# Cross-attention masked by GpSimd behind the exponential, in place of mask products in the key-major scores

## The chip, the core and the metric

The kernel runs on one core of a Trainium2 chip. Its engines work side by side, each through its own list of instructions in the written order: TensorE (PE, matrix products into PSUM), VectorE (DVE), ScalarE (ACT), GpSimd (POOL) and SyncE (SP, which issues transfers). They wait for each other by semaphores. The metric is the time of one execution on the device in microseconds (us).

## The reference, cut to what matters

One decoder layer over 32 sequences of 128 tokens with 256 channels: retention, cross-attention against a context, and a mixture of experts, each followed by a layer norm. The cross-attention has 16 heads of 16 channels and, though it looks into another tensor, a causal mask:

```
q = split(querys, Wq);  k = split(keys, Wk);  v = split(values, Wv)
scores = einsum('bhqd,bhkd->bhqk', q, k) * scale
scores = where(causal[None, None], scores, -inf)
weights = softmax(scores, axis=-1)
attn = einsum('bhqk,bhkd->bhqd', weights, v)
return attn.transpose(0, 2, 1, 3).reshape(B, T, D) @ Wo.T + bo
```

## The kernel before, in words

The first stage goes through the 32 sequences in steps, and each engine has a function `step(k)` that lists what it does in step k. The steps are a software pipeline: in step k an engine works on the retention of sequence k, on the first half of the cross-attention of k-1, the second half of k-2, the second norm of k-3 and the routing of k-4. Even and odd steps list the same pieces in different order. The second stage sends 256-row slots through the experts; between the two lies a `drain`, in which the last sequences finish while slot 0 is under way.

The scores of the cross-attention are computed twice. `max_scores` (PE) computes them with queries on the partitions, adds a mask by 16 small products, and VectorE takes the row maximum (`att_max`). The maxima are turned, split into two parts and copied into `max_rows` by ScalarE. `att_scores` (PE) then computes the scores with keys on the partitions: 8 products of one 32-row tile each (L673, two matmul records to a product), 16 products that add -1e30 at the masked places (L678), and 4 products that subtract the maximum of each query (L682). The four 32-row tiles r write to four PSUM banks `ps_s[r]`. ScalarE's `att_exp` (L1051) takes the exponential of each bank into `att_p[:, r, :]`, 128 keys by 4 heads x 128 queries. `att_values` (PE, L694) waits for all four and multiplies them with the values; a column of ones in the values gives the sums of the softmax.

On GpSimd, `step` holds one-column powers for the norms (`gn_rstd` L1676 to L1679, `rstd` L1697), two 128x256 additions (`xb_` L1669, `x1_bo_` L1703), the shares of the two chosen experts (`shares`) and the indirect transfers that send a sequence's rows to their experts (`send`). Steps 20 to 27 also hold a subtraction of 128x512 for the first expert's weights (L1753).

The names that the rows below use: `bank` is any PSUM bank, `l2var` and `l2rstd` are the variance and its inverse root for the second norm of k-3, `gm` holds the moments of the retention's group norm of k, `xb` the residual of k with a bias added.

Of the kernel before, what the change touches and what calls it, by code (L numbers as in the profile page):

```python
# [6 lines left out]
B, T, C = 32, 128, 256  # L7
# [5 lines left out]
TW = 32  # L13
NT = P // TW
PAIR = TW // HD
HPT = NCH * PAIR
# [47 lines left out]
def decoder_kernel(nc, x, turned, kv_blocks, w_qkv, gn_scale, gn_shift, wq_t, wk_t, wv_t, wo_t, bo,  # L64
# [3 lines left out]
    ALU, ACT, AX = mybir.AluOpType, mybir.ActivationFunctionType, mybir.AxisListType  # L68
# [3 lines left out]
    with ctx:  # L72
# [6 lines left out]
        def ab(name, shape, dt=f32):  # L79
            return attention.enter_context(nc.sbuf_tensor(name, shape, dt))  # L80

        def sem(name):
            return ctx.enter_context(nc.semaphore(name))
# [52 lines left out]
        rows_s = [bits[:, (6 + b) * P:(7 + b) * P] for b in range(NT)]  # L136
        above, below = bits[:, 10 * P:10 * P + TW], bits[:, 10 * P + TW:10 * P + 2 * TW]
# [38 lines left out]
        att_p = ab("att_p", [P, NT, HPT * T])  # L176
# [90 lines left out]
        def ps_out(g, half):  # L267
# [5 lines left out]
            w_high w_split xc_high xc_split got_bias prep_k k_out prep_q q_out prep_v v_out prep_kx kx_out  # L273
            ret_scores ret_decayed ret_done y_sums gn_mean gn_moments gn_chain gn_rstd y_back xb_done y_centred
            ln1_chain ln1_var ln1_rstd x1_done x1_bo_done x1_T x1_T_out qx qx_out
            max_scores att_maxed max_twice max_T max_hi_out max_split max_out att_scores att_exp att_done o_out o_turned
            rden_done att_norm att_back att_back_out att_proj
            ln2_chain ln2_var ln2_rstd x2_done x2_again x2_T x2_T_out logits lg_out
            top_chain gap_done picked ranked rank_read put_chain placed share_chain shared
# [4 lines left out]
        s = {k: sem(k) for k in names}  # L284
# [14 lines left out]
        def count(eng, e):  # L299

            return eng.value_load(tab_i[0:1, 0, e:e + 1], min_val=1, max_val=N_TOK // SLOT)
# [9 lines left out]
        def first(c, k):  # L311

            return c.n < k
# [5 lines left out]
        def run(stage, c, *more):  # L319
            if c.exists():  # L320
                stage(c, *more)
# [15 lines left out]
        def apart(eng):  # L337

            eng.sem_inc(s["passed"], 1)
# [161 lines left out]
        def _(pe):  # L501
            mm, tr = nc.tensor.matmul, nc.tensor.transpose

            def tile(r):
                return slice(r * TW, (r + 1) * TW)
# [124 lines left out]
            def columns(r, b):  # L630
                return ps_s[r][:, :].rearrange("p (h s) -> p h s", s=T)[:, :, tile(b)]
# [34 lines left out]
            def att_scores(c):  # L666

                for k in range(NCH):
                    at = slice(k * PAIR * T, (k + 1) * PAIR * T)
                    for r in range(NT):  # L670
                        if k == 0 and (c.n + 2 < B):
                            pe.wait_ge(s["ret_decayed"], 4 * (c.n + 2) + r + 1)
                        mm(ps_s[r][:, at], kxT[c.n // 2 % 2][tile(r), k, c.n % 2 * T:(c.n % 2 + 1) * T],  # L673
                           qx_own[c.r % 2][tile(r), k, :, :].rearrange("p j t -> p (j t)"),
                           start=(k == 0), stop=False)
                for b in range(NT):
                    for r in range(NT):
                        mm(columns(r, b), rows_s[b][tile(r), :],  # L678
                           below[tile(r), :].unsqueeze(1).to_broadcast([TW, HPT, TW]), start=False, stop=False)
                pe.wait_ge(s["max_out"], c.n + 1)  # L680
                for r in range(NT):
                    mm(ps_s[r][:, :], ones_f[tile(r), :], max_rows[tile(r), :, :].rearrange("p i t -> p (i t)"),  # L682
                       start=False, stop=True).then_inc(s["att_scores"], 1)

            def att_values(c):

                pe.wait_ge(s["att_exp"], 4 * (c.n + 1))
                if c.n + 2 < B:
                    pe.wait_ge(s["gn_moments"], c.n + 3)
                for i in range(HPT):  # L690
                    at = slice(i * T, (i + 1) * T)
                    for r in range(NT):
                        h = (i // PAIR * NT + r) * PAIR + i % PAIR
                        last = mm(ps_y[tile(r), at], v_att[c.n % 3][:, h, :], att_p[:, r, at],  # L694
                                  start=(i == 0), stop=(i == HPT - 1))
                last.then_inc(s["att_done"], 1)
# [196 lines left out]
            def drain():  # L893
# [6 lines left out]
                fc0(2)  # L900
                att_proj(At(B - 3))
                att_scores(At(B - 2))
                rank(At(B - 4))
                pe.wait_ge(s["qx_out"], B)
# [757 lines left out]
        def _(pool):  # L1662
            G = nc.gpsimd

            def xb_(c):
                pool.wait_ge(s_load[c.r], 16 * (c.g + 1))
                if not first(c, 1):
                    pool.wait_ge(s["ln1_chain"], LN1 * (c.n - 1) + 1)
                G.tensor_tensor(xb[:, :], x_t[c.r][:, :], gnb[:, :], ALU.add).then_inc(s["xb_done"], 1)  # L1669
# [11 lines left out]
            def shares(c):  # L1681

                row1, row2 = x2_row[c.r]
                pool.wait_ge(s["gap_done"], c.n + 1)
                ch = Chain(pool, s["share_chain"], SHARE * c.n)
                ch.link(G.tensor_tensor(gap_e[:, :], base_e, gap[:, :], ALU.pow))
                ch.link(G.tensor_tensor(gap_s[:, :], gap_e[:, :], one_c, ALU.add))
                ch.link(G.tensor_tensor(row1[:, C:C + 1], gap_s[:, :], minus_one, ALU.pow))
                G.tensor_tensor(row2[:, C:C + 1], gap_e[:, :], row1[:, C:C + 1], ALU.mult)
                G.tensor_tensor(row1[:, C + 1:C + 2], tok[:, :], one_c, ALU.mult)  # L1690
                ch.link(G.tensor_tensor(row2[:, C + 1:C + 2], tok[:, :], one_c, ALU.mult))
                G.tensor_tensor(tok[:, :], tok[:, :], t_c, ALU.add).then_inc(s["shared"], 1)
                pool.wait_ge(s["shared"], c.n + 1)

            def rstd(c, out_ap, var_ap, wait, done):
                pool.wait_ge(s[wait], c.n + 1)
                G.tensor_tensor(out_ap, var_ap, half_neg[:, 0:1], ALU.pow).then_inc(s[done], 1)  # L1697
# [7 lines left out]
            def send(c):  # L1705
                pool.wait_ge(s["placed"], c.n + 1)
                apart(pool)
                pool.wait_ge(s["x2_again"], c.n + 1)
                apart(pool)
                for k in range(2):  # L1710
                    G.indirect_dma_start(sent_flat, bass.IndirectOffsetOnAxis(pos[c.r][:, k:k + 1], 0),  # L1711
                                         x2_row[c.r][k][:, :], None).then_inc(s_sent[c.r], 16)
# [12 lines left out]
            def drain():  # L1725

                rstd(At(B - 3), l2rstd[:, :], l2var[:, :], "ln2_var", "ln2_rstd")
                shares(At(B - 4))
                send(At(B - 4))
                shares(At(B - 3))  # L1730
                rstd(At(B - 2), l2rstd[:, :], l2var[:, :], "ln2_var", "ln2_rstd")
                send(At(B - 3))
                shares(At(B - 2))
                for r in range(4):
                    pool.wait_ge(s_total[r], 16 * len(range(r, EARLY_SEQ, 4)))
                add(0, 0)
                rstd(At(B - 1), l2rstd[:, :], l2var[:, :], "ln2_var", "ln2_rstd")
                send(At(B - 2))
                add(1, 0)
                shares(At(B - 1))  # L1740
                send(At(B - 1))
                pool.wait_ge(s["tab_ready"], 1)
                slots.extend(count(pool, e) for e in range(E))
                for g in range(2, EARLY):
                    add(g, 0)
# [13 lines left out]
            def step(k):  # L1759
                if k % 2 == 0:  # L1760
                    run(rstd, At(k - 3), l2rstd[:, :], l2var[:, :], "ln2_var", "ln2_rstd")
                    run(xb_, At(k))
                    run(gn_rstd, At(k))
                    run(shares, At(k - 4))
                    run(rstd, At(k), l1rstd[:, :], l1var[:, :], "ln1_var", "ln1_rstd")
                    run(x1_bo_, At(k))
                    run(send, At(k - 4))
                else:
                    run(xb_, At(k))
                    run(rstd, At(k - 3), l2rstd[:, :], l2var[:, :], "ln2_var", "ln2_rstd")  # L1770
                    run(gn_rstd, At(k))
                    run(shares, At(k - 4))
                    run(rstd, At(k), l1rstd[:, :], l1var[:, :], "ln1_var", "ln1_rstd")
                    run(x1_bo_, At(k))
                    run(send, At(k - 4))
                if SPLIT <= k < SPLIT + HC // SPLITS:
                    for j in range(SPLITS):
                        first_low(SPLITS * (k - SPLIT) + j)
# [111 lines left out]
```

## Time and profile before

| what | value |
|---|---|
| three runs | 985.74, 986.08, 988.63 us (median 986.08) |
| span of the profiled execution | 984.6 us |
| busy in it: PE, DVE, ACT, POOL | 923.6, 663.6, 607.6, 381.9 us |
| attention stage, without drain | to about 490 us |

The profile records one execution. Its span is the time from its first to its last instruction; the runs include a little more around it. Busy time of PE is modelled at the ends of matmuls, since they overlap, so that a busy PE is not a PE at its peak.

### The profile page before, as it was taken

How to read it: one execution, taken by the hardware profiler on the slowest of the kernel's cores; microseconds unless marked ns; L12 is line 12 of the kernel's file. 1: busy time of each engine (PE TensorE's matmuls, PEld its weight loads, DVE VectorE, ACT ScalarE, POOL GpSimd, SP SyncE). 2: the span in 40 equal slices, each digit the busy share in tenths (PEclk: the TensorE clock that was granted, in tenths of full speed). 3: DMA queues.
4: the chain of work that ended last, by engine and by line, in shares of the span. 5: the costliest groups of instructions: out<-in, count | busy, mean ns of one | idle time of the engine just before them, and what ended most of it. 6: DMA issues, size and time to landing. Idle time of an engine off the chain costs nothing.

```text
span 984.6 us, 29858 instructions
## 1 busy us (share of the span) xinstructions
PE 923.6 (94%) x10845; PEld 821.1 (83%) x10845; DVE 663.6 (67%) x1977; ACT 607.6 (62%) x1531; POOL 381.9 (39%) x639
## 2 busy tenths in 40 slices
PE   6899999999999999999987999999999999999950
PEld 4788888888888888888777999999999999999950
DVE  4577787777877877877744677575755775665536
ACT  4556656656556666666556566576765675665536
POOL 0224554555544656555524422222222223222223
PEclk9999999999999999999989999999999999999985
DMA  8111141111111111113012552523434433523228
GB/s 280 50 34 57 61 142 45 56 56 66 56 46 44 63 59 61 51 54 110 29 34 50 120 139 44 139 45 67 120 57 130 100 83 57 131 43 48 43 48 325
DMA packets 57361, 79.90 MB, mean 81 GB/s; under 512 B 5728, under 2 KB 46048, under 8 KB 57120
## 3 DMA queue, kind: packets, MB, share of 16 engines
q1 hardware_dynamic: 41504, 58.50, 18.1%
q0 software_dynamic: 13536, 18.16, 10.6%
q10 hardware_dynamic: 2208, 1.73, 0.6%
q8 instruction: 70, 1.15, 0.5%
q14 instruction: 43, 0.35, 0.1%
HBM read 52.10 MB, written 29.71 MB: 83 GB/s over the span
## 4 chain that ended last, share of the span: by engine, by line
PE 79%; ACT 7%; DVE 5%; issue 4%; DMA 2%; SPq 1%; POOL 1%; ACTq 0%; another core or an unknown queue 0%; DVEq 0%; POOLq 0%
PE bank L828 16%; PE bank L842 11%; PE bank L511 11%; PE bank L844 5%; PE bank L647 4%; PE bank L673 4%; PE bank L573 3%; PE bank L718 3%; PE bank L694 3%; PE bank L626 3%; PE bank L598 3%; PE bank L593 2%; ACT h_f L1171 2%; PE bank L732 2%; ACT last_out L1243 1%
## 5 line engine op out<-in xcount | busy, mean ns | idle before, releaser
L828 PE MATMUL bank<-xs_hi,w_both 128*128 128x256 f32 x1152 | 242.2, 287 | 1.3 <-DVE xs_lo L1471 0.8
L1165 ACT ACTIVATE h_parts<-bank,bfc_s 128x256 fp32r<-128x256 f32 x288 | 139.9, 486 | 154.6 <-PE bank L828 150.5
L1721 POOL DMA_INDIRECT residual_sum<-y_w,meta_i x72 | 114.6, 1591 | 299.6 <-DVE y_w L1543 275.7
L1501 DVE TENSOR_TENSOR h_parts<-h_f,h_parts 128x256 fp32r<-128x256 f32 x288 | 121.4, 426 | 140.2 <-ACT h_f L1171 136.6
L842 PE MATMUL bank<-w_both,h_parts 128*128 128x512 f32 x544 | 200.0, 398 | 1.1 <-DVE h_parts L1501 1.1
L828 PEld LDWEIGHTS bank<-xs_hi,w_both 128*128 128x128 f32 x1152 | 191.5, 190 | 9.4 <-issue 1.6
L828 PE MATMUL bank<-xs_lo,w_both 128*128 128x256 f32 x576 | 162.9, 283 | 0.0
L844 PE MATMUL bank<-w_both,h_parts 128*128 128x256 f32 x544 | 153.1, 281 | 0.0
L1171 ACT ACTIVATE h_f<-bank,bfc_s 128x256 f32<-128x256 f32 x288 | 139.4, 484 | 3.9 <-DVE h_parts L1501 3.4
L842 PEld LDWEIGHTS bank<-w_both,h_parts 128*128 128x128 f32 x544 | 102.5, 188 | 20.0 <-DVE h_parts L1501 4.0
L828 PEld LDWEIGHTS bank<-xs_lo,w_both 128*128 128x128 f32 x576 | 109.7, 191 | 0.0
L844 PEld LDWEIGHTS bank<-w_both,h_parts 128*128 128x128 f32 x544 | 102.7, 189 | 0.0
L1273 DVE TENSOR_REDUCE row_max<-bank 128x4 f32<-128x512 f32 x128 | 79.4, 682 | 5.5 <-PE bank L651 5.5
L1268 DVE TENSOR_TENSOR ret_p<-bank,decay 128x512 f32<-128x512 f32 x128 | 79.3, 682 | 1.6 <-PE bank L573 1.6
L1051 ACT ACTIVATE att_p<-bank 128x512 f32<-128x512 f32 x128 | 66.1, 602 | 18.9 <-PE bank L682 18.7
L1711 POOL DMA_INDIRECT sent_rows<-x_row,pos x64 | 64.1, 1001 | 22.2 <-issue 14.5
L647 PE MATMUL bank<-kxT,qx_own 32*128 32x128 f32 x1024 | 45.0, 287 | 0.0
L673 PE MATMUL bank<-qx_own,kxT 32*128 32x256 f32 x512 | 44.4, 401 | 0.0
L511 PE MATMUL bank<-h_parts,wqk_hi 128*128 128x256 f32 x128 | 39.2, 306 | 4.5 <-DVE xc_lo L1260 3.8
L647 PEld LDWEIGHTS bank<-kxT,qx_own 32*128 32x128 f32 x1024 | 36.2, 185 | 6.1 <-issue 3.0
L1015 ACT ACTIVATE v_ret<-bank 128x256 f32<-128x256 f32 x32 | 12.3, 384 | 46.6 <-PE bank L511 46.6
L511 PE MATMUL bank<-wv_hi,h_parts 128*128 128x256 f32 x128 | 38.8, 303 | 2.1 <-ACT q_own L1003 2.0
(186 smaller groups left out, 2138.2 us busy)
## 6 DMA issues: line engine op xcount, KB each, us to landing
rows<-sent_rows SPq DMA_DIRECT2D x37, 258.0 KB
xc_raw<-in_turned SPq DMA_DIRECT2D x32, 256.0 KB, 3.0
w_raw<-in_w_fc SPq DMA_DIRECT2D x8, 1024.0 KB
w_raw<-in_w_proj SPq DMA_DIRECT2D x8, 1024.0 KB
x_t<-in_x SPq DMA_DIRECT2D x32, 128.0 KB, 2.2
residual_sum<-x_row SPq DMA_DIRECT2D x32, 128.0 KB, 1.7
last_in<-residual_sum SPq DMA_DIRECT2D x7, 512.0 KB, 7.8
result<-last_out SPq DMA_DIRECT2D x7, 512.0 KB, 2.7
```

The source lines that it names most:

```text
L511: last = mm(to, left, right, start=(n == 0), stop=(n == len(passes) - 1))
L647: mm(ps_s[r][:, at], qx_own[c.r % 2][tile(r), k, j, :], kxT[c.n // 2 % 2][tile(r), k, c.n % 2 * T:(c.n % 2 + 1) * T], start=(k == 0 and j ...
L673: mm(ps_s[r][:, at], kxT[c.n // 2 % 2][tile(r), k, c.n % 2 * T:(c.n % 2 + 1) * T], qx_own[c.r % 2][tile(r), k, :, :].rearrange("p j t -> p ...
L828: last = mm(ps_h(g, j), w[:, at:at + P], v[:, k, :], start=(n == 0), stop=(n == 3 * NCH - 1))
L842: mm(ps_sum[half][:, :], h_hi[j % 4][:, cols], w[:, :, at:at + C], start=(j == 0), stop=False)
L844: last = mm(to, h_lo[j % 4][:, cols], w[:, 0, at:at + C], start=False, stop=(j == HC - 1))
L1165: A(h_hi[j % 4][:, :], ps_h(g, j), ACT.Gelu_apprx_tanh, bias=bias)
L1171: A(h_f[j % 2][:, :], ps_h(g, j), ACT.Gelu_apprx_tanh, bias=bias)\
L1268: V.tensor_tensor(ret_p[:, r, :], ps_s[r][:, :], decay[:, r, :], ALU.mult)\
L1273: V.reduce_max(row_max[:, r, 0:HPT], ps_s[r][:, :].rearrange("p (h s) -> p h s", s=T), AX.X)\
L1501: V.tensor_tensor(h_lo[j % 4][:, :], h_f[j % 2][:, :], h_hi[j % 4][:, :].bitcast(f32), ALU.subtract).then_inc(s["h_split"], 1)
L1721: G.indirect_dma_start(total, bass.IndirectOffsetOnAxis(meta_i[:, half:half + 1], 0), y_w[:, half, :], None, compute_op=ALU.add)\
```

## The change

The 16 mask products leave `att_scores`. In their place GpSimd zeroes the masked places of `att_p` behind the exponential: four selections (`affine_select`) for a sequence, each over 128x512, which keep an element where query minus key is at least 0 and write 0 elsewhere. `att_values` waits for the selections in place of the exponentials. The masks of `max_scores` stay, and so do the constants, the exponentials and every other engine's list. In even steps GpSimd takes up the selections behind `rstd` and ahead of `xb_`, in odd steps behind `rstd` and ahead of `gn_rstd`; in the drain they stand behind `rstd` of the sequence before.

```
@@ att_scores (PE)
-                for b in range(NT):
-                    for r in range(NT):
-                        mm(columns(r, b), rows_s[b][tile(r), :],
-                           below[tile(r), :].unsqueeze(1).to_broadcast([TW, HPT, TW]), start=False, stop=False)
                 pe.wait_ge(s["max_out"], c.n + 1)
@@ att_values (PE)
-                pe.wait_ge(s["att_exp"], 4 * (c.n + 1))
+                pe.wait_ge(s["att_masked"], 4 * (c.n + 1))
@@ GpSimd
+            no_weight = pool.to_reg(0.0)
+
+            def att_mask(c):
+
+                for r in range(NT):
+                    pool.wait_ge(s["att_exp"], 4 * c.n + r + 1)
+                    G.affine_select(out=att_p[:, r, :], in_=att_p[:, r, :], pattern=[[0, HPT], [1, T]], base=0,
+                                    channel_multiplier=-1, compare_op=ALU.is_ge, fill=no_weight)\
+                        .then_inc(s["att_masked"], 1)
@@ drain (GpSimd)
                 rstd(At(B - 3), l2rstd[:, :], l2var[:, :], "ln2_var", "ln2_rstd")
+                att_mask(At(B - 2))
                 shares(At(B - 4))
...
                 rstd(At(B - 2), l2rstd[:, :], l2var[:, :], "ln2_var", "ln2_rstd")
+                att_mask(At(B - 1))
                 send(At(B - 3))
@@ step (GpSimd)
                 if k % 2 == 0:
                     run(rstd, At(k - 3), l2rstd[:, :], l2var[:, :], "ln2_var", "ln2_rstd")
+                    run(att_mask, At(k - 2))
                     run(xb_, At(k))
...
                 else:
                     run(xb_, At(k))
                     run(rstd, At(k - 3), l2rstd[:, :], l2var[:, :], "ln2_var", "ln2_rstd")
+                    run(att_mask, At(k - 2))
                     run(gn_rstd, At(k))
```

PE's list in an even step (k = 4), before, from the projection of the queries to the retention's values. L673 are the scores, L678 the mask products, L682 the subtraction of the maximum:

```order
L626 MATMUL bank<-x1T,wq_s 128x128 x4
L718 MATMUL bank<-wo_s,attT 128x256 x2
L673 MATMUL bank<-qx_own,kxT 128x256 x8
L678 MATMUL bank<-bits 128x4x32 x16
L682 MATMUL bank<-max_rows,ones_f 128x512 x4
L593 MATMUL bank<-qkT,kvb 32x128 x4
L598 MATMUL bank<-ret_p,v_ret 32x128 x8
```

The same place in the changed kernel, where L678 is now the subtraction of the maximum:

```order
L626 MATMUL bank<-x1T,wq_s 128x128 x4
L714 MATMUL bank<-wo_s,attT 128x256 x2
L673 MATMUL bank<-qx_own,kxT 128x256 x8
L678 MATMUL bank<-max_rows,ones_f 128x512 x4
L593 MATMUL bank<-qkT,kvb 32x128 x4
L598 MATMUL bank<-ret_p,v_ret 32x128 x8
```

The 16 mask products are gone, and nothing else has moved on PE.

GpSimd's list at the start of the same step, before, with the semaphores that each instruction waits for:

```order
L1697 TENSOR_TENSOR l2rstd<-l2var,small 128x1 [waits ln2_var]
L1669 TENSOR_TENSOR xb<-x_t,gnb 128x256 [waits ln1_chain,loaded0]
L1676 TENSOR_TENSOR gmsq<-gm 128x1 [waits gn_moments]
L1677 TENSOR_TENSOR gvar<-gm,gmsq 128x1 [waits gn_chain]
L1678 TENSOR_TENSOR gvar<-gvar,small 128x1 [waits gn_chain]
L1679 TENSOR_TENSOR grstd<-gvar,small 128x1 [waits gn_chain]
```

And in the changed kernel:

```order
L1703 TENSOR_TENSOR l2rstd<-l2var,small 128x1 [waits ln2_var]
L1667 AFFINE_SELECT att_p<-att_p 128x512 [waits att_exp] x4
L1675 TENSOR_TENSOR xb<-x_t,gnb 128x256 [waits ln1_chain,loaded0]
L1682 TENSOR_TENSOR gmsq<-gm 128x1 [waits gn_moments]
L1683 TENSOR_TENSOR gvar<-gm,gmsq 128x1 [waits gn_chain]
L1684 TENSOR_TENSOR gvar<-gvar,small 128x1 [waits gn_chain]
L1685 TENSOR_TENSOR grstd<-gvar,small 128x1 [waits gn_chain]
```

Four selections now stand between l2rstd and xb, each with a wait for its exponential; what follows keeps its order.

## Rows read from the trace of the kernel before

**Rows 1.** The page: span, and busy time (share of span) of each engine.

```profile
span 984.6 us, 29858 instructions
...
PE 923.6 (94%) x10845; PEld 821.1 (83%) x10845; DVE 663.6 (67%) x1977; ACT 607.6 (62%) x1531; POOL 381.9 (39%) x639
```

**Rows 2.** Busy time by stretches of the span, in us.

```profile
core 0: us, PE busy (x) PEld busy (x) DVE busy (x) ACT busy (x) POOL busy (x), PEclk, DMA share, GB/s
...
200.00:300.00 100.00, 100.00 (x1588) 86.32 (x1588) 78.77 (x244) 62.22 (x169) 53.33 (x118) 1.00 0.18 58
300.00:400.00 100.00, 100.00 (x1644) 86.24 (x1646) 77.65 (x238) 65.83 (x176) 56.62 (x121) 1.00 0.16 54
```

**Rows 3.** PE's group of the mask products: count, busy us, mean ns.

```profile
L678 PE MATMUL bank<-bits 32*128 32x128 bf16 x512 | 20.4, 215 | 0.0
```

**Rows 4.** Timeline of PE, even step: start us, us, instruction.

```profile
314.23 1.15 PE L673 MATMUL bank<-qx_own,kxT 32*128 32x256 f32 x15
...
315.22 0.37 PE L673 MATMUL bank<-qx_own,kxT 32*128 32x256 f32 x1
...
315.63 0.47 PE L682 MATMUL bank<-max_rows,ones_f 32*128 32x512 f32 x1
...
320.21 0.54 PE L694 MATMUL bank<-att_p,v_att 128*32 128x128 f32 x12
```

**Rows 5.** Timeline of PE, an odd step and the drain.

```profile
305.03 0.40 PE L651 MATMUL bank<-bits 32*128 32x128 bf16 x16
305.36 0.44 PE L726 MATMUL bank<-small,x_row 128*128 128x128 f32 x2
305.73 0.53 PE L694 MATMUL bank<-att_p,v_att 128*32 128x128 f32 x12
...
497.99 0.40 PE L678 MATMUL bank<-bits 32*128 32x128 bf16 x16
498.18 0.49 PE L682 MATMUL bank<-max_rows,ones_f 32*128 32x512 f32 x4
```

**Rows 6.** Timeline of ScalarE: the exponentials of an odd and an even step.

```profile
300.49 2.07 ACT L1051 ACTIVATE att_p<-bank 128x512 f32<-128x512 f32 x4 [0.29 <-PE bank L682]
...
315.98 2.06 ACT L1051 ACTIVATE att_p<-bank 128x512 f32<-128x512 f32 x4 [0.91 <-PE bank L682]
```

**Rows 7.** Timeline of POOL, even step; in brackets the idle time ahead and its releaser.

```profile
316.42 0.57 POOL L1697 TENSOR_TENSOR l2rstd<-l2var,small 128x1 f32<-128x1 f32 x1 [2.50 <-DVE l2var L1339]
316.97 0.72 POOL L1669 TENSOR_TENSOR xb<-x_t,gnb 128x256 f32<-128x256 f32 x1
320.06 0.19 POOL L1676 TENSOR_TENSOR gmsq<-gm 128x1 f32<-128x1 f32 x1 [2.38 <-DVE gm L1289]
...
325.10 0.55 POOL L1697 TENSOR_TENSOR l1rstd<-l1var,small 128x1 f32<-128x1 f32 x1 [1.19 <-DVE l1var L1313]
```

**Rows 8.** Timeline of POOL, odd step.

```profile
300.31 0.57 POOL L1697 TENSOR_TENSOR l2rstd<-l2var,small 128x1 f32<-128x1 f32 x1
304.11 0.19 POOL L1676 TENSOR_TENSOR gmsq<-gm 128x1 f32<-128x1 f32 x1 [3.23 <-DVE gm L1289]
```

**Rows 9.** POOL's groups by line: count, busy us, mean ns of one.

```profile
L1669 POOL TENSOR_TENSOR xb<-x_t,gnb 128x256 f32<-128x256 f32 x32 | 23.3, 729 | 0.4
...
L1753 POOL TENSOR_TENSOR w_both<-w_raw,w_both 128x512 fp32r<-128x512 f32 x8 | 10.3, 1282 | 0.2
...
L1676 POOL TENSOR_TENSOR gmsq<-gm 128x1 f32<-128x1 f32 x32 | 6.2, 193 | 86.2 <-DVE gm L1289 86.2
```

**Rows 10.** Timeline of VectorE, even step, where it reads grstd.

```profile
323.11 0.48 DVE L1304 SCALAR_TENSOR_TENSOR x_pre<-y_c,grstd,xb 128x256 f32<-128x256 f32 x1
```

**Rows 11.** Timelines of ScalarE and PE in the drain, last sequence.

```profile
518.16 1.28 ACT L1051 ACT_TABLE_LOAD   x1
519.45 2.07 ACT L1051 ACTIVATE att_p<-bank 128x512 f32<-128x512 f32 x4
...
521.57 1.08 PE L694 MATMUL bank<-att_p,v_att 128*32 128x128 f32 x32 [1.31 <-ACT att_p L1051]
...
525.20 0.39 PE L828 MATMUL bank<-xs_hi,w_both 128*128 128x256 f32 x1 [0.80 <-DVE xs_lo L1471]
```

More of the change, by code:

```diff
@@ L275, in decoder_kernel @@
             ln1_chain ln1_var ln1_rstd x1_done x1_bo_done x1_T x1_T_out qx qx_out
-            max_scores att_maxed max_twice max_T max_hi_out max_split max_out att_scores att_exp att_done o_out o_turned
+            max_scores att_maxed max_twice max_T max_hi_out max_split max_out att_scores att_exp att_masked att_done o_out o_turned
             rden_done att_norm att_back att_back_out att_proj
```

## The prediction

> **What bounds the kernel now.** I read first the page's busy times, then busy time by stretches. TensorE (PE) is busy for 94% of the span, GpSimd (POOL) for 39% [rows 1]. The change touches only the attention stage, which runs to about 490 us and a little into the slots behind it, so the stretches matter more than the mean: from 200 to 300 and from 300 to 400 us PE is busy for 100.00 of 100 us, VectorE for about 78, ScalarE for 62 to 66, POOL for 53 to 57 [rows 2]. PE takes its instructions in the written order and waits for nobody there, so a step of this stage is as long as PE's list. The ends of matmuls are modelled, so I take costs from one start to the next. Whatever is taken off PE's list shortens the step, and whatever makes PE wait in the middle lengthens it. POOL has room on average. What counts is where its new work falls: between the exponential and the products with the values.
>
> **What the change removes.** 16 mask products for each of 32 sequences, 512 matmuls [rows 3]. Their 214 ns each don't add up, since four row tiles run side by side: in the first scores of the drain, where nothing disturbs the block, the first mask product starts at 497.99 and the first product behind the block at 498.18, 0.19 us for all 16 [rows 5]. The same 16 products in the other scores (L651), with the change to the next kind of matmul, take 305.03 to 305.36, 0.33 us [rows 5]. In an even step the block also hides a little of the late fourth row tile (the last L673 starts at 315.22, the last L682 at 315.63, 0.41 us later) [rows 4], which leaves the price between those two. I take 0.2, nearest the undisturbed block; bounds 0.19 and 0.33. The loop holds 30 of these blocks (sequences 0 to 29): 30 x 0.2 = 6.0 us off PE's list (5.7 to 9.9). The two in the drain I count at nothing, as PE waits for others there anyway [rows 11].
>
> **What it adds.** Four selections of 128x512 fp32 on POOL per sequence. None stands in the trace. The nearest row above is a POOL subtraction of the same 128x512 with two inputs, 1282 ns (L1753); 128x256 takes 729 and 128x1 takes 193 [rows 9], so a two-input operation costs about 0.19 us and (1282 - 193)/511 = 2.13 ns an element. A selection reads one tensor, not two. If reading is what a POOL element costs, half the slope stays: 0.19 + 512 x 1.07 ns = 0.73 us. That is my lower bound, 1.28 my upper one. I call the price of one X and take 0.73, because the rows say that cost goes with what is streamed; nothing in them shows what forming an index, comparing and choosing costs, so the choice is weak and the range has to carry it. Independent POOL instructions start about 0.05 us before the reported end of the one ahead (l2rstd 316.42 + 0.57, xb at 316.97) [rows 7], so four take 4X - 0.15.
>
> The Trainium skill (GPSIMD Engine Reference, sections Specifications and Performance pitfalls) gives compare-and-select loops 1.03 cycles an element when unrolled by two and 2.03 when not, at 1.2 GHz. With 0.19 us of start that would be an estimate of 0.63 or 1.06 us; by the first the sum below is about -5, by the second about +15 us. No run here shows which.
>
> **Even steps.** The exponentials start at 315.98 [rows 6]. POOL is not free then: l2rstd stands ahead of the masks and ends at 316.99, as it waits for VectorE's l2var [rows 7]. That wait does not move with the 0.2 us, since the removed block lies behind it. Masks start at 317.04 and end at 317.04 + 4X - 0.15; 0.1 us for the signal. PE comes to the values at 320.21 [rows 4], with the change at 320.01. PE then waits 4X - 3.02, which is -0.1, nothing, at X = 0.73, and binds from X = 0.755. So at my price the masks just fit: the first four exponentials, ret_values and max_scores are the cover. Without cover, each 0.1 us of X costs 0.4 us in each of 15 even steps, and everything behind att_values in PE's list (logits, prep_v, o_turn, max_turn, the next step) moves with it.
>
> **Odd steps.** l2rstd ends at 300.88, the first exponential at 300.49 + about 0.6 - 0.2 [rows 6, 8]. Masks start at 300.94; the values come at 305.73, then 305.53 [rows 5]. The wait is 4X - 4.64: 1.7 us of room at 0.73, binding from 1.16.
>
> **What queues behind the masks on POOL.** In even steps xb and the gn_rstd chain: masks end at 319.8, xb at 320.5, so gmsq starts 0.5 us late against 320.06, and grstd is ready at 321.9 where VectorE asks for it at 323.11 [rows 7, 10]. Shares follow; l1rstd, which feeds the transposition of x1, sat idle 1.19 us for VectorE [rows 7], so 0.5 us is hidden. In odd steps gmsq had been idle 3.23 us [rows 8], and the masks (300.94 to 303.7) fill just that hole. If X grew to 1, gn_rstd would be late in even steps too, but PE would wait at the values by then and give that time back.
>
> **The drain.** The last sequence has no cover. Its exponentials start at 519.45 behind a table load, and PE sits idle for 1.31 us until they are done, at 521.57 [rows 11]. Masks begin at 520.1 (first exponential + 0.6 + 0.05) and end at 520.1 + 4X - 0.15 + 0.1, which makes the values 4X - 1.52 later: 1.4 us at 0.73. turn_rows(1) stands behind them in PE's list, and slot 1 already starts with a wait of 0.80 us for the split of those rows [rows 11], so I count it in full. The sequence before it has its exponentials and values in cover like an odd step.
>
> **Sum.** -6.0 + 15 x max(0, 4X - 3.02) + 15 x max(0, 4X - 4.64) + (4X - 1.52). At X = 0.73: -6.0 + 0 + 0 + 1.4 = -4.6 us. The profiled execution has a span of 984.6 [rows 1] and the three runs have a median of 986.08, 1.5 more, which I leave as it is: 986.08 - 4.6 = 981.5.
>
> **Rivals.**
> 1. The selection is dearer than its cover, so the wait of PE for att_masked in the even steps takes the place of the products: slower. The sum changes sign at X = 0.82. Halfway between my bounds, X = 1.0, it is -6.0 + 14.7 + 0 + 2.5 = +11.2, 997.3; at the full two-input price, 1.28, it is -6.0 + 31.5 + 7.2 + 3.6 = +36.3, 1022.4. For it: the only row of this size is at 1.28, and l2rstd delays the masks exactly where the room is short. Against it: that row reads twice as much. Chance 0.41, half of it above X = 1.06, where the sum is +15. The Trainium skill's figure without unrolling would land at that point.
> 2. Nothing that can be measured: either X lies between 0.78 and 0.87, where waits eat what the products gave (sum within 3 us), or the 0.2 us does not shorten the step, because the fourth row tile waits for VectorE's ret_decay (the late L673 at 315.22 [rows 4]) and the ones product behind it starts no earlier. Then +1.4 from the drain alone: about 987.5. Against the second: the exponentials are released by that ones product, and 0.41 us lie between the two. Chance 0.15.
> 3. The gain is larger, 0.33 us a block, with X near 0.63: -9.9 + 1.0 = -8.9, 977.2. It shares the side of my forecast. Chance 0.08.
>
> **How the numbers follow.** 0.3% of 986, 3 us, is what a measurement of this kernel can tell from no change. My forecast, X below 0.78 at 0.2 us a block, has 0.36, and with the third case faster has 0.44; the same 0.15; slower 0.41. The forecast's own range is 979 to 983. Since the sign hangs on X, the range reaches into the first rival up to +16 us and down to the third: 977.5 to 1002, which leaves out about 2 in 10, nearly all of it above.
>
> **What would show it.** Right: selections of about 0.7 us, PE busy for 100.00 of 100 us between 200 and 400 us, no wait of att_values for POOL in the loop, a step shorter by 0.2 us in even and odd alike, and in the drain a wait of the last values for the mask, longer by about 1.4 us. Wrong: a selection of 0.9 us or more with a wait of PE at the values in every even step (4X - 3.02 long) and none in the odd ones, or steps as long as before without such waits, which would mean that the removed products were never on the path. The step most likely to fail is the price of one selection.

## The result and the profile after

The changed kernel takes 983.37 us (median of 20 runs, 981.83 to 985.67) beside 986.00 for the kernel before (20 runs on the same chips): a ratio of 0.9979 [0.9969, 0.9988]. That is 2.1 us off 986. The interval leaves 1 out, so it is a gain, but it is below the 3 us that the prediction called telling, and less than half of the 4.6 us that it forecast.

The page of the changed kernel, span and busy times, answers to [rows 1]:

```profile
span 981.6 us, 28963 instructions
...
PE 920.4 (94%) x10333; PEld 813.8 (83%) x10333; DVE 687.0 (70%) x1977; ACT 607.2 (62%) x1531; POOL 463.8 (47%) x767
```

PE is 3 us less busy and POOL 82 us more, since the products left the one and the selections came to the other. VectorE, to which the change gave nothing to do, is 23 us busier with the same 1977 instructions. So some of its instructions take longer, and the prediction has no term for that.

Busy time by stretches, as in [rows 2]:

```profile
core 0: us, PE busy (x) PEld busy (x) DVE busy (x) ACT busy (x) POOL busy (x), PEclk, DMA share, GB/s
...
200.00:300.00 100.00, 100.00 (x1527) 85.77 (x1518) 84.18 (x247) 63.83 (x173) 70.81 (x144) 1.00 0.19 60
300.00:400.00 100.00, 98.18 (x1497) 82.92 (x1496) 84.00 (x236) 64.73 (x173) 71.92 (x146) 1.00 0.16 52
```

PE still waits for nobody from 200 to 300 us, but has 1.8 us of holes from 300 to 400. That second stretch is where steps 20 to 27 put the subtraction `first_low` (L1753 before, L1761 now) into POOL's list.

To measure the loop alone I take ScalarE's copy of the attention output, `att_o`, once a step, from the first one in a profile to the twenty-ninth, 28 steps. Before:

```profile
51.33 0.60 ACT L1055 ACTIVATE att_o<-bank 128x512 f32<-128x512 f32 x1 [2.50 <-PE bank L694]
...
471.56 0.60 ACT L1055 ACTIVATE att_o<-bank 128x512 f32<-128x512 f32 x1 [0.66 <-PE bank L694]
```

That is 420.23 us. After:

```profile
53.76 0.60 ACT L1051 ACTIVATE att_o<-bank 128x512 f32<-128x512 f32 x1 [2.49 <-PE bank L690]
...
471.28 0.60 ACT L1051 ACTIVATE att_o<-bank 128x512 f32<-128x512 f32 x1 [0.66 <-PE bank L690]
```

417.52 us, 2.7 less. The lengths of single steps say where it came from. Ordinary steps took 15.66 and 14.37 us in turn before and take 15.38 and 14.10 now: 0.26 to 0.29 less in each of the first 18. But the eight steps that hold `first_low` take 15.61, 15.40, 15.55, 15.07, 15.53, 15.06, 15.54 and 15.07: each second one is longer than before by 0.7 to 1.0 us, and the others keep only 0.05 to 0.13 of their gain. The two steps behind them gain 0.31 and 0.09. (The start, up to the first of these points, also differs, by 2.4 us; see the end of this document.)

**The even step**, which the prediction saw as the tight one, on POOL and PE (compare [rows 7] and [rows 4]):

```profile
start us, us, engine line op out<-in xcount [idle before <-releaser]
314.13 0.57 POOL L1703 TENSOR_TENSOR l2rstd<-l2var,small 128x1 f32<-128x1 f32 x1 [2.50 <-DVE l2var L1335]
314.68 2.39 POOL L1667 TENSOR_SCALAR_AFFINE_SELECT att_p<-att_p 128x512 f32<-128x512 f32 x4
317.05 0.76 POOL L1675 TENSOR_TENSOR xb<-x_t,gnb 128x256 f32<-128x256 f32 x1
317.76 0.19 POOL L1682 TENSOR_TENSOR gmsq<-gm 128x1 f32<-128x1 f32 x1
...
317.65 1.08 PE L690 MATMUL bank<-att_p,v_att 128*32 128x128 f32 x32
```

Four selections take 2.39 us, 0.60 from one start to the next. They end at 317.07, and PE takes up the values at 317.65 without a wait. The selection is cheaper than its forecast of 0.73 and below its lower bound, and the cover holds.

**The odd step with `first_low`** is where the time is lost. POOL and VectorE of the changed kernel:

```profile
326.97 1.29 POOL L1761 TENSOR_TENSOR w_both<-w_raw,w_both 128x512 fp32r<-128x512 f32 x1
328.20 0.73 POOL L1675 TENSOR_TENSOR xb<-x_t,gnb 128x256 f32<-128x256 f32 x1
328.90 0.56 POOL L1703 TENSOR_TENSOR l2rstd<-l2var,small 128x1 f32<-128x1 f32 x1
329.44 2.44 POOL L1667 TENSOR_SCALAR_AFFINE_SELECT att_p<-att_p 128x512 f32<-128x512 f32 x4
...
329.50 1.90 DVE L1343 TENSOR_SCALAR x_row<-x_pre,l2mv,l2rstd 128x256 f32<-128x256 f32 x1 [1.73 <-POOL l2rstd L1703]
331.32 1.11 DVE L1256 TENSOR_TENSOR xc_lo<-xc_raw,h_parts 128x512 fp32r<-128x512 f32 x1
```

and VectorE of the kernel before at the same place:

```profile
332.10 0.41 DVE L1347 TENSOR_SCALAR x_row<-x_pre,l2mv,l2rstd 128x256 f32<-128x256 f32 x1 [1.74 <-POOL l2rstd L1697]
332.43 0.69 DVE L1260 TENSOR_TENSOR xc_lo<-xc_raw,h_parts 128x512 fp32r<-128x512 f32 x1
```

`first_low` makes l2rstd late, in both kernels by the same amount (VectorE idles 1.73 and 1.74 us for it). In the changed kernel l2rstd also opens POOL's way to four selections. Their exponentials began 1.75 us earlier (they run from 327.69 to 329.75), so that no selection waits for one, and the first starts 0.06 us ahead of VectorE's `x_row`. `x_row` then takes 1.90 us in place of 0.41, and `xc_lo` behind it 1.11 in place of 0.69: VectorE comes out of the two 1.9 us late. In ordinary odd steps the pair is delayed by 0.7 us only, which VectorE's slack absorbs:

```profile
298.84 2.89 POOL L1667 TENSOR_SCALAR_AFFINE_SELECT att_p<-att_p 128x512 f32<-128x512 f32 x4
...
298.90 0.72 DVE L1343 TENSOR_SCALAR x_row<-x_pre,l2mv,l2rstd 128x256 f32<-128x256 f32 x1 [0.68 <-POOL l2rstd L1703]
299.55 1.11 DVE L1256 TENSOR_TENSOR xc_lo<-xc_raw,h_parts 128x512 fp32r<-128x512 f32 x1
```

There too `x_row` starts 0.06 us behind the first selection, so the common start alone does not make the long wait. What differs in the rows is that the exponentials began only 0.71 us before the selections (298.13 to 300.20), so that the later ones are still running. Whether that is what lets `x_row` in earlier was not tested.

Where it reaches PE is seen at its weight loads, which come ahead of each product. The waits of PEld in the stretch with `first_low`, 315 to 440 us, for these releasers:

```profile
engine line waited for: us in total, times, longest us
...
PEld bank L664 <- DVE row_max L1275: 1.8, 4, 0.4
...
PEld bank L690 <- POOL att_p L1667: 1.4, 3, 0.9
...
PEld bank L722 <- DVE x_row L1343: 0.7, 3, 0.2
```

Together 3.9 us. (The rows left out hold waits that were there before, such as 2.7 us for att_n.) The wait for att_p is the even step with `first_low`, where POOL is late itself. There `first_low` and `xc_lo` lie on each other (`xc_lo` takes 1.45 us there before the change too), l2var and so l2rstd come late, and the selections end when PE is already waiting:

```profile
342.05 1.28 POOL L1761 TENSOR_TENSOR w_both<-w_raw,w_both 128x512 fp32r<-128x512 f32 x1
345.63 0.57 POOL L1703 TENSOR_TENSOR l2rstd<-l2var,small 128x1 f32<-128x1 f32 x1 [2.30 <-DVE l2var L1335]
346.17 2.44 POOL L1667 TENSOR_SCALAR_AFFINE_SELECT att_p<-att_p 128x512 f32<-128x512 f32 x4
...
342.44 1.45 DVE L1256 TENSOR_TENSOR xc_lo<-xc_raw,h_parts 128x512 fp32r<-128x512 f32 x1
345.39 0.15 DVE L1335 TENSOR_SCALAR l2var<-l2mv 128x1 f32<-128x1 f32 x1
...
348.67 1.08 PE L690 MATMUL bank<-att_p,v_att 128*32 128x128 f32 x32 [0.62 <-POOL att_p L1667]
```

**The drain.** The last sequence's exponentials, selections and values (compare [rows 11]):

```profile
515.75 2.06 ACT L1047 ACTIVATE att_p<-bank 128x512 f32<-128x512 f32 x4
516.42 2.40 POOL L1667 TENSOR_SCALAR_AFFINE_SELECT att_p<-att_p 128x512 f32<-128x512 f32 x4 [2.17 <-ACT att_p L1047]
518.87 1.08 PE L690 MATMUL bank<-att_p,v_att 128*32 128x128 f32 x32 [2.29 <-POOL att_p L1667]
```

The values start 3.12 us behind the first exponential, against 2.12 before (519.45 to 521.57 in [rows 11]): the selections cost 1.0 us at this place.

### The profile page after: what moved, and what is told of

Its sections match the earlier page's. It is cut to its first block, busy times and chain, and to the rows that moved or that the text cites. A ratio compares the mean times of both kernels' runs of the same rounds, so it can differ in the third digit from the quotient of the medians.

```text
span 981.6 us, 28963 instructions
## 1 busy us (share of the span) xinstructions
PE 920.4 (94%) x10333; PEld 813.8 (83%) x10333; DVE 687.0 (70%) x1977; ACT 607.2 (62%) x1531; POOL 463.8 (47%) x767
## 3 DMA queue, kind: packets, MB, share of 16 engines
q0 software_dynamic: 13536, 18.16, 10.8%
q10 hardware_dynamic: 2208, 1.73, 0.6%
## 4 chain that ended last, share of the span: by engine, by line
PE 70%; DVE 11%; ACT 7%; issue 6%; POOL 3%; DMA 2%; ACTq 0%; DVEq 0%; SPq 0%; POOLq 0%
PE bank L824 16%; PE bank L838 11%; PE bank L511 9%; PE bank L840 5%; PE bank L673 3%; PE bank L647 3%; PE bank L573 3%; PE bank L714 2%; PE bank L626 2%; PE bank L690 2%; PE bank L598 2%; DVE row_max L1269 2%; ACT h_f L1167 2%; PE bank L593 1%; ACT last_out L1239 1%
## 5 line engine op out<-in xcount | busy, mean ns | idle before, releaser
L1667 POOL TENSOR_SCALAR_AFFINE_SELECT att_p<-att_p 128x512 f32<-128x512 f32 x128 | 82.2, 671 | 6.4 <-ACT att_p L1047 6.3
L1047 ACT ACTIVATE att_p<-bank 128x512 f32<-128x512 f32 x128 | 66.1, 603 | 10.8 <-PE bank L678 10.8
L673 PE MATMUL bank<-qx_own,kxT 32*128 32x256 f32 x512 | 44.8, 401 | 0.0
L1703 POOL TENSOR_TENSOR l2rstd<-l2var,small 128x1 f32<-128x1 f32 x32 | 18.1, 565 | 49.1 <-DVE l2var L1335 48.4
```

What stands on the lines that cost most here:

```text
L1667: G.affine_select(out=att_p[:, r, :], in_=att_p[:, r, :], pattern=[[0, HPT], [1, T]], base=0, channel_multiplier=-1, compare_op=ALU.is_ge, ...
```

## The experiments

The theory: the products give 0.27 us a step, and the steps with `first_low` give most of it back, because there POOL's selections meet VectorE's `x_row`, which then holds up PE through row_max and x_row. Its rivals: PE is held there by the selections' own lateness alone, with VectorE's longer instructions hidden; or the products gave less than they seem, and the loss is work that merely moved.

**No mask at all.** `att_mask` leaves POOL's lists, and the values wait for the exponentials. The cross-attention is not masked, so the routing behind it is other than the reference's, and only the attention stage is compared.

```
-                pe.wait_ge(s["att_masked"], 4 * (c.n + 1))
+                pe.wait_ge(s["att_exp"], 4 * (c.n + 1))
...
-                    run(att_mask, At(k - 2))
```

> The products are gone and no selection takes their place, so the cross-attention looks at all keys; other tokens may choose other experts, and only the attention stage is to be compared. All theories: 0.27 us off every step of the stage, from step 3 to step 28, so about 7 us by step 28 against the kernel before. My theory (the selections hold VectorE up in steps 20 to 27): steps 21 to 28 lose nothing here, and VectorE's x_row stays at 0.41 us in all of them. Rival (those steps lose their gain for another reason, such as the clock or the weights' split itself): steps 21 to 28 are again as long as before.

Measured: one run of 978.37, span 976.3. `att_o` goes from 53.39 to 465.73:

```profile
53.39 0.60 ACT L1051 ACTIVATE att_o<-bank 128x512 f32<-128x512 f32 x1 [2.50 <-PE bank L690]
...
465.73 0.60 ACT L1051 ACTIVATE att_o<-bank 128x512 f32<-128x512 f32 x1 [0.66 <-PE bank L690]
```

412.34 us, 7.9 less than before, and every step is shorter by 0.26 to 0.30 (one by 0.34), those with `first_low` too (15.38 and 14.10). `x_row` takes 0.41 us in all of those steps but one (0.58). So the products were on the path everywhere, and the selections take 5.2 us of 7.9 back in the loop (417.52 less 412.34), 4.9 of it in the eight steps. The rival that the products gave less is out.

**Both masks.** The products are put back, and the selections stay.

```
+                for b in range(NT):
+                    for r in range(NT):
+                        mm(columns(r, b), rows_s[b][tile(r), :],
+                           below[tile(r), :].unsqueeze(1).to_broadcast([TW, HPT, TW]), start=False, stop=False)
```

> The changed kernel with the 16 products put back, so that the scores are masked twice and the values wait for the selections: the cost of the selections alone. My theory: ordinary steps are as long as before (the selections fit), steps 21 to 28 lose about 4 us in all, the drain about 1 us: 986 + 5 = 991 us. Rival (the selections cost nothing, and only 0.2 us a step was gained): 986 to 987.

Measured: 990.47 (6 runs) beside 985.32, ratio 1.0048 [1.0032, 1.0063]. The loop takes 423.34, 3.1 more than before; 3.0 of it lies in the steps with `first_low`, where 14.38 becomes 15.40, 14.99, 15.06 and 15.06. The drain again has its 3.11 us. 3.1 + 1.0 = 4.1, against 4.7 by the ratio (3.2 to 6.2). The selections alone cost, and where the first theory says; with the longer steps that the products make, they cost 3.1 in place of 5.2.

**The selections of odd steps behind x_row.** POOL waits until VectorE's normalised row (`x_row`) of that step is done. That takes the collision away and makes POOL later.

```
-            def att_mask(c):
+            def att_mask(c, after_x2=False):
 
+                if after_x2 and c.n >= 1:
+                    pool.wait_ge(s["x2_done"], c.n)
...
-                    run(att_mask, At(k - 2))
+                    run(att_mask, At(k - 2), True)
```

> The changed kernel, but in odd steps the selections wait for VectorE's x_row of the same step. My theory (in the odd steps among 20 to 27 the selections start with l2rstd and keep VectorE's x_row from SBUF for 1.5 us): x_row falls from 1.90 to about 0.41 us there, the waits of PE for row_max go, and 1.5 to 2.5 us come back: about 981. Rival (POOL simply has too much to do in these steps): the selections end later, PE waits longer, 983.4 or more.

Measured: 981.97 (6 runs), ratio 0.9959 [0.9942, 0.9975]. The odd step with `first_low`, POOL and VectorE:

```profile
328.02 0.56 POOL L1705 TENSOR_TENSOR l2rstd<-l2var,small 128x1 f32<-128x1 f32 x1
329.10 2.78 POOL L1669 TENSOR_SCALAR_AFFINE_SELECT att_p<-att_p 128x512 f32<-128x512 f32 x4 [0.53 <-DVE x_row L1343]
...
328.62 0.42 DVE L1343 TENSOR_SCALAR x_row<-x_pre,l2mv,l2rstd 128x256 f32<-128x256 f32 x1 [1.74 <-POOL l2rstd L1705]
328.94 0.69 DVE L1256 TENSOR_TENSOR xc_lo<-xc_raw,h_parts 128x512 fp32r<-128x512 f32 x1
```

The selections start 0.5 us later, and `x_row` is back at 0.42. `xc_lo` now starts ahead of them and is back at 0.69; it is the first selection that takes longer, 1.02 us. So the experiment takes away both delays of VectorE, and does not tell the one from the other. PEld's waits for row_max are gone, those for x_row fall from 0.7 to 0.4 us, and those for the selections grow from 1.4 to 1.8:

```profile
PEld bank L690 <- POOL att_p L1669: 1.8, 5, 0.8
...
PEld bank L722 <- DVE x_row L1343: 0.4, 2, 0.2
```

The loop takes 413.91: 3.6 of the 5.2 us are won back by making POOL wait longer (2.0 by the two ratios, where 1.5 to 2.5 were expected). That speaks for the collision, and against the rival by which the selections' lateness alone is the cause. The rest, 1.6, lies for the most part in that lateness in even steps: the four of them with `first_low` take 14.71, 14.37, 14.35 and 14.37, where 14.10 would be had.

**first_low where POOL has room.** It leaves the end of steps 20 to 27 and goes behind `gn_rstd` in the odd steps 13 to 27; ScalarE's half of that split goes to the odd steps 11 to 25, so that its data are there.

```
+                    if k in range(LOW_FROM, LOW_FROM + 2 * HC, 2):
+                        first_low((k - LOW_FROM) // 2)
...
-                if SPLIT <= k < SPLIT + HC // SPLITS:
-                    for j in range(SPLITS):
-                        first_low(SPLITS * (k - SPLIT) + j)
```

> The changed kernel, but POOL's eight subtractions for the first expert's weights stand behind gn_rstd in the odd steps 13 to 27 (where VectorE reads PSUM) and no longer at the end of steps 20 to 27; ScalarE's eight copies for them stand in the odd steps 11 to 25. Both theories of the lost gain (VectorE kept from SBUF, or POOL overloaded in those steps): l2rstd is no longer late, x_row falls from 1.90 to 0.7 to 0.8 us, every step keeps its 0.27 us, and 4 to 5 us come back: 978.5 to 979.5. Rival (the loss does not come from these subtractions): 983.4.

Measured: 978.24 (6 runs), ratio 0.9925 [0.991, 0.994]. Busy time by stretches:

```profile
200.00:300.00 100.00, 100.00 (x1520) 85.79 (x1513) 84.17 (x246) 65.37 (x176) 74.63 (x148) 1.00 0.19 60
300.00:400.00 100.00, 100.00 (x1524) 85.99 (x1522) 83.22 (x247) 65.72 (x179) 75.02 (x147) 1.00 0.16 54
```

PE has no hole left, with POOL and VectorE as busy as in the changed kernel or more. The loop takes 412.42, the same as with no mask at all. `x_row` still takes 0.77 us on average, but nobody is late by it. The whole loss in the loop hung on where `first_low` and its split stood, ahead of l2rstd.

**The same move in the kernel before**, to see whether it is a gain by itself.

```
+                    if k in range(LOW_FROM, LOW_FROM + 2 * HC, 2):
+                        first_low((k - LOW_FROM) // 2)
```

> The kernel before, with its products and without selections, but with POOL's eight subtractions moved into the gap of the odd steps. My theory: they cost PE nothing where they stood, so moving them gives nothing: 985 to 986. Rival (they were a cost before already, and the gain of the move has nothing to do with the selections): 981 to 982.

Measured: 984.60 (12 runs) beside 985.48, ratio 0.9989 [0.9978, 1.0]; the loop takes 420.20, as before. Without selections, `first_low` costs nothing where it stood. The move pays only together with the change.

**The last sequence by products.** On top of the move, sequence 31 keeps its mask products, its selections go, and its values wait for the exponentials.

```
+                if c.n == B - 1:
+                    for b in range(NT):
...
-                pe.wait_ge(s["att_masked"], 4 * (c.n + 1))
+                pe.wait_ge(s["att_exp" if c.n == B - 1 else "att_masked"], 4 * (c.n + 1))
```

> The kernel of the run before with POOL's subtractions moved into the gap of the odd steps, and the last sequence of all masked by the 16 products again, so that its values wait for the exponentials alone. My theory: the selections of that sequence cost the drain about 1.0 us (3.12 us from its first exponential to its values, where 2.12 were before), and this comes back: 977.2. Rival (the drain hides it behind the wait for the rows of slot 1): 978.2, the same as without.

Measured: 977.25 (7 runs, 975.42 to 981.52) beside 985.48, ratio 0.9906 [0.989, 0.9922], the fastest kernel here. The drain:

```profile
512.07 2.06 ACT L1054 ACTIVATE att_p<-bank 128x512 f32<-128x512 f32 x4
...
514.19 1.94 PE L697 MATMUL bank<-att_p,v_att 128*32 128x128 f32 x32 [1.31 <-ACT att_p L1054]
```

2.12 us from the first exponential to the values, as before: the 1.0 us at the values is shown in the trace. The times do not show it, since the two versions ran on different chips and their intervals overlap. Whether the 1.0 us goes on to slot 1 is hidden in this pair by TensorE's granted clock: slot 1's products start 7.50 us behind the first exponential with the selections (clock 0.63 from the values to slot 1) and 7.45 us without them (0.50). The run with the selections behind x_row has the same 0.50 there as this one:

```profile
512.69 2.06 ACT L1047 ACTIVATE att_p<-bank 128x512 f32<-128x512 f32 x4
515.81 1.94 PE L690 MATMUL bank<-att_p,v_att 128*32 128x128 f32 x32 [2.29 <-POOL att_p L1669]
521.16 0.58 PE L824 MATMUL bank<-xs_hi,w_both 128*128 128x256 f32 x1 [0.23 <-DVE xs_lo L1467]
...
519.52 0.58 PE L831 MATMUL bank<-xs_hi,w_both 128*128 128x256 f32 x1 [0.22 <-DVE xs_lo L1473]
```

The first three rows are that run's, the last is this one's. Slot 1 starts 8.47 us behind the first exponential with the selections and 7.45 us without them: at the same clock the 1.0 us is carried on.

**Fills in place of the selections.** The products mask, as before; in the selections' places POOL fills a scratch of 128x512, an instruction that reads nothing, and the values wait for it. (The cut leaves out the products put back and a wait of POOL for its own earlier fills.)

```
-                    G.affine_select(out=att_p[:, r, :], in_=att_p[:, r, :], pattern=[[0, HPT], [1, T]], base=0,
-                                    channel_multiplier=-1, compare_op=ALU.is_ge, fill=no_weight)\
+                    G.memset(written[:, r, :], 0.0)\
                         .then_inc(s["att_masked"], 1)
```

> The kernel before with its products, and in the places of the selections POOL only writes: four fills of a 128x512 scratch tile, each waiting for its exponential, and the values wait for the fills. If it is reading that keeps VectorE from SBUF, x_row and xc_lo stay at 0.41 and 0.68 us, and steps 21 to 28 are as long as before or lose 0.3 us at most: 986 to 987. If a POOL instruction of any kind keeps it out, x_row is long again (about 0.7, and longer in the odd steps among 20 to 27), xc_lo is not, and 1 to 3 us are lost. Rival (POOL has too much to do, port or not): steps 21 to 28 lose what the selections made them lose, 990.

Measured: 988.57 (12 runs), ratio 1.0026 [1.0015, 1.0037]. VectorE's `x_row` and `xc_lo`, and the fill, from the views by source and by line (mean ns behind the busy time):

```profile
L1348 DVE TENSOR_SCALAR x_row<-x_pre,l2mv,l2rstd x27: 411/414/1524, 64.1 to 455.0; 128x256 f32<-128x256 f32 x27
...
L1261 DVE TENSOR_TENSOR xc_lo<-xc_raw,h_parts 128x512 fp32r<-128x512 f32 x27 | 21.6, 802 | 0.0
...
L1674 POOL MEMSET written<- 128x512 f32 x128 | 62.8, 532 | 13.1 <-ACT att_p L1052 13.1
```

`xc_lo` stays at 802 ns, against 796 before, while selections raise it to 1021 with the same products on PE: this instruction, which reads two tensors, is lengthened by the selections, which read, and not by the fills, which only write. `x_row` has its median of 414, but goes up to 1524 where it meets four fills in a row: fills hold it too, as the second of the expectations has it. The loop takes 420.66, only 0.4 more than before, so a delay of 1.1 us by `x_row` alone is nearly all absorbed; with selections and the same products (both masks) VectorE is 1.9 us late, the even steps are late too, and the loop loses 3.1. The values of the last sequence start 2.70 us behind the first exponential, 0.6 more than before. Loop and values make 1.0 of the 2.6 us that the ratio gives; where the rest (0.5 to 2.6 by the interval) lies stays open.

**The changed kernel once more**, to see whether its late start comes again.

> The changed kernel once more, for a second look at its first 24 us, where the profile showed a granted clock of 0.72 and the kernel before 0.93. If that is chance, it will be the other level in some of these runs; if the change causes it, 0.72 again, and the third value is written at about 53.7 us.

Measured: one run of 984.73, span 981.4; `att_o` goes from 53.52 to 470.95, 417.43 us. The loop's time is the same to 0.1 us, and the granted clock of the first 24 us is 0.72 again.

The loop's difference to before and the delay of the last values in the drain, beside the times (the interval is that of the ratio, on 986 us):

| kernel | loop | drain | sum | by the ratio |
|---|---|---|---|---|
| changed | -2.7 | +1.0 | -1.7 | -2.1 (-3.1 to -1.2) |
| both masks | +3.1 | +1.0 | +4.1 | +4.7 (3.2 to 6.2) |
| selections behind x_row | -6.3 | +1.0 | -5.3 | -4.0 (-5.7 to -2.5) |
| first_low moved | -7.8 | +1.0 | -6.8 | -7.4 (-8.9 to -5.9) |
| and the last by products | -7.7 | 0 | -7.7 | -9.3 (-10.8 to -7.7) |
| before, first_low moved | 0 | 0 | 0 | -1.1 (-2.2 to 0) |
| fills | +0.4 | +0.6 | +1.0 | +2.6 (1.5 to 3.6) |

The sum lies outside the interval for the fills alone, and on its edge for the last two before them. That agreement is not proof. The columns are from one profile each, and the sum leaves out what else differs between the profiles: the start by up to 4 us, and the time behind the loop, which is 513.1 us before and 509.3 to 513.9 in the others, with the granted clock at its lower level in different stretches of the drain. The step behind the 28 is left out too; it takes 15.89 before and 15.41 in the kernels with selections and without products in the loop.

## Where the prediction was right, and the step that failed

**The bound.** Right: PE's list sets the step, and every step without a new wait became shorter by what was taken off it.

**The products.** 0.2 us a block was too little: the runs show 0.28 on average, in even and odd steps alike, inside the bounds of 0.19 and 0.33. The choice went to the undisturbed block in the drain [rows 5]; the loop's price lies between that and the block with a change of kind. That is 7.9 us over the 28 steps (no mask at all) where 0.2 would make 5.6. (The mean of one product in [rows 3] is 215 ns, not 214; nothing rests on it.)

**The selection.** 0.73 was too much: 0.60, below the bound of 0.73 that was to be the lowest. Half the slope of a two-input operation is not a floor for a one-input one. By the Trainium skill (GPSIMD Engine Reference, sections Specifications and Performance pitfalls) the estimate for the unrolled loop was 0.63, and the measured 0.60 agrees with that one of its two figures. Rival 1, the dearer selection, is out. It was not the step that failed, though the prediction named it as the likeliest to.

**Even and odd steps.** For the steps that the rows came from, right: at X = 0.60 both formulas give no wait, and there is none. The 0.1 us for the signal and the start 0.05 behind l2rstd had no row: in the drain the values start 0.05 behind the last selection (518.82 to 518.87), and in the even step the selections start 0.02 ahead of l2rstd's end (314.70), which leaves a little more room than the formula. But the rows stood at 300 to 325 us, in steps whose l2rstd `first_low` did not delay, and the count multiplied them by 15 and 15. Eight of the steps are not like them. This is the first half of the step that failed: **the cover was worked out on two steps and taken for all thirty**, so that both cover terms of the sum came out at 0. What is left of the loop's loss when VectorE's collision is taken away, 1.6 us, is for the most part this half. [Rows 9] had `first_low`, 1.28 us, in it as a price only.

**What queues behind the masks.** The other half, and the larger: the prediction followed what stands behind the selections **on POOL** (xb, gn_rstd, shares; there it was right, in the even step gmsq starts right behind xb at 317.76 and PE does not feel it), and left out what runs **beside** them on VectorE. POOL's l2rstd releases VectorE's `x_row` and the selections at the same moment, and where `first_low` has made l2rstd late, `x_row` and `xc_lo` together come out 1.9 us late in place of 0.7. Of the 5.2 us lost in the loop, 3.6 come back when the selections wait for `x_row`. By the Trainium skill (SBUF — State Buffer, section Who interferes with whom) VectorE and GpSimd share a pair of ports as a lock, a VectorE instruction with two inputs in SBUF meets a GpSimd instruction that reads but not one that only writes, and tensor_scalar, in a mode that takes both ports, can meet either. The runs agree: `xc_lo` is lengthened by selections and not by fills, `x_row` by both (in which mode it runs, no row shows). What they add is that GpSimd instructions in a row held `x_row` over more than one of them: 1.90 - 0.41 = 1.5 us against 0.60 for one selection.

**The drain.** The mechanism was right and the size follows from X: 4 x 0.60 - 1.52 = 0.9 was to come, and 1.0 came, not the 1.4 of X = 0.73. At an equal clock it is carried on to slot 1, as was counted.

**The sum.** Products -7.9, collisions and late selections with `first_low` +5.2, drain +1.0: -1.7, beside -2.1 measured. In the forecast of -4.6 the gain of the products was too small, the cost of the drain too large, and the loss in the steps with `first_low` was missing. The second rival had the right size for the wrong reason: the waits that ate the gain are not those of the ordinary even step.

## What to carry to other kernels

When work moves to GpSimd, look at two lists: what waits behind it on GpSimd, and which VectorE instruction on SBUF tensors starts at the same semaphore. If one GpSimd result releases both, let the long one wait for the short one. A cover read from one step holds only for steps with the same neighbours, so look for steps that carry something extra and work those out apart. When a gain comes back smaller than its parts, move the extra work before giving the change up: here a move that is worth nothing alone (0.9989 [0.9978, 1.0]) brought the change from 0.9979 to 0.9925.

## What the runs showed of the hardware that was not expected

- A selection of 128x512 fp32 on GpSimd starts every 0.60 us in a row. Reported one by one it is 671 ns, which includes the waits for VectorE and the overlap with the next:

```profile
L1667 POOL TENSOR_SCALAR_AFFINE_SELECT att_p<-att_p 128x512 f32<-128x512 f32 x128 | 82.2, 671 | 6.4 <-ACT att_p L1047 6.3
```

  Two numbers beside it: a fill of the same tile 532 ns, a two-input subtraction 1283.
- VectorE's `x_row` (128x256, tensor_scalar) is 0.41 us undisturbed, mostly 0.72 (odd steps) or 0.83 (even steps) beside selections, and 1.90 in the odd steps with `first_low`, where four selections follow each other without waiting for an exponential. The profile's page shows it as busy time of VectorE, not as a wait, so it is found by comparing the durations of one line, not in the view of waits.
- The start differs between profiled executions by up to 4 us, and the granted clock goes with it. The first `att_o` stands at 51.33, 51.59 and 52.82 us in the three where the clock was 0.99 to 1.00 from 12 to 51 us. It stands at 53.39, 53.52, 53.63 and 53.76 in the four where it was 0.58 to 0.61 from 12 to 24 us, nearly all of that at the lower level of 1.2 GHz, and at 54.69, 54.70 and 55.28 in the three where it was 0.87 to 0.94 from 24 to 51 us. The first and the last group hold kernels with the products and kernels without them in the loop. The middle one holds only kernels without them, the changed one among them; that the change brings the low clock is not shown.
